# Reordering the two-sequence tail of a four-layer kernel on TensorE and VectorE

**Profile.** The page is one execution under the profiler, slowest core; times in us unless marked ns, Lnnn a source line. Parts: engine busy times, 40 slices in busy tenths (PEclk is TensorE's granted clock), DMA queues, the critical chain, the costliest instruction groups (busy, mean ns, idle before and its releaser), DMA issues.

```text
span 1830.3 us, 26593 instructions
## 1 busy us (share of the span) xinstructions
PE 1796.1 (98%) x9470; PEld 1396.7 (76%) x9470; DVE 1334.4 (73%) x1839; ACT 1152.2 (63%) x2376; POOL 766.3 (42%) x689
## 2 busy tenths in 40 slices
PE   6999999999999999999999999999999999999998
PEld 5788887777777777777777777777777777777644
DVE  6476547697869676977687769776977787778655
ACT  3353447677667766767686758676867686766422
POOL 4511233355235634552465336434643464333232
PEclk9999999999999999999999999999999999999999
DMA  4244442344244424442343234323432343333001
GB/s 141 71 125 122 146 135 93 128 132 144 70 133 133 139 71 131 144 134 81 116 155 121 87 115 156 115 87 127 150 110 88 126 160 100 105 103 126 35 1 46
DMA packets 172643, 206.00 MB, mean 113 GB/s; under 512 B 11617, under 2 KB 116449, under 8 KB 172386
## 3 DMA queue, kind: packets, MB, share of 16 engines
q1 hardware_dynamic: 172514, 204.32, 35.4%
HBM read 200.35 MB, written 3.93 MB: 112 GB/s over the span
## 4 chain that ended last, share of the span: by engine, by line
PE 93%; DVE 4%; ACT 1%; issue 1%; DMA 0%; SPq 0%; POOL 0%; DVEq 0%; ACTq 0%
PE PS L1376 24%; PE PS L1386 18%; PE PS L1432 18%; PE PS L1419 10%; PE PS L1347 8%; PE PS L1358 4%; PE PS L1397 3%; PE PS L1521 1%; PE PS L1407 1%; DVE acc L1031 1%; PE PS L1443 1%; PE PS L1538 1%; PE PS L1529 1%; PE PS L1553 1%; DMA xb_raw<-up_wT_in 0%
## 5 line engine op out<-in xcount | busy, mean ns | idle before, releaser
L1031 DVE SCALAR_TENSOR_TENSOR acc<-PS,par_all,acc 128x510 f32<-128x510 f32 (+2 forms) x480 | 356.6, 743 | 190.9 <-ACT acc L667 186.6
L687 ACT ACTIVATE E<-csb,bias_t 128x256 f32<-128x256 f32 (+1 forms) x1024 | 381.2, 449 | 83.0 <-PE PS L1419 83.0
L350 POOL TENSOR_TENSOR wo_lo<-wo_raw,wo_hi 128x512 fp32r<-128x512 f32 x128 | 165.4, 1292 | 479.6 <-ACT wo_hi L711 479.6
L1046 DVE TENSOR_TENSOR E<-E,cbm 128x768 f32<-128x768 f32 x256 | 292.9, 1155 | 0.0
L1376 PE MATMUL PS<-xn_hi,wx_hi 128*128 128x512 f32 x640 | 265.6, 415 | 3.5 <-DVE acc L1031 3.5
L1376 PE MATMUL PS<-xn_lo,wx_hi 128*128 128x512 f32 x640 | 250.7, 392 | 0.0
L1376 PE MATMUL PS<-xn_hi,wx_lo 128*128 128x512 f32 x640 | 249.8, 390 | 0.0
L368 POOL TENSOR_TENSOR sqsum<-sqsum,sq 128x512 f32<-128x512 f32 x112 | 150.5, 1344 | 186.8 <-ACT sq L706 186.8
L1386 PE MATMUL PS<-xn_hi,wg_hi 128*128 128x512 f32 x512 | 210.1, 410 | 0.0
L1432 PE MATMUL PS<-wo_hi,yn_hi 128*128 128x512 f32 x512 | 203.4, 397 | 0.8 <-DVE yn_lo L1065 0.8
L1386 PE MATMUL PS<-xn_hi,wg_lo 128*128 128x512 f32 x512 | 200.3, 391 | 0.0
(11 more groups left out here) (175 smaller groups left out, 3304.7 us busy)
## 6 DMA issues: line engine op xcount, KB each, us to landing
csb<-cs_rows SPq DMA_DIRECT2D x128, 768.0 KB, 5.1
wo_raw<-out_wT_in SPq DMA_DIRECT2D x128, 256.0 KB, 2.7
wx_raw<-in_wT_in SPq DMA_DIRECT2D x80, 256.0 KB, 2.9
wg_raw<-in_wT_in SPq DMA_DIRECT2D x64, 256.0 KB, 2.9
xb_raw<-gate_wT_in SPq DMA_DIRECT2D x28, 256.0 KB, 3.0
xb_raw<-up_wT_in SPq DMA_DIRECT2D x28, 256.0 KB, 3.3
dw_raw<-down_wT_in SPq DMA_DIRECT2D x28, 256.0 KB, 2.6
out<-total SPq DMA_DIRECT2D x8, 256.0 KB, 2.0
```

The costliest lines, as they stand in the source:

```text
L350: nc.gpsimd.tensor_tensor(lo, value, hi.bitcast(F32), ALU.subtract).then_inc(done, 1)
L687: a = nc.scalar.activation(E[:, c % 2, b, h, ROWS[s]], csb[:, c % 2, h, b, ROWS[s]], ACT.Exp, bias=bias_t[:, 4 * (d % 2) + 2 * b + s, GH * ...
L1031: nc.vector.scalar_tensor_tensor(out=dst, in0=by_batch(PS[:, BX, :])[:, :, 0:SEQ - k], scalar=tap_par(d, t, 3 - k), in1=dst, op0=ALU.mult, ...
L1046: nc.vector.tensor_tensor(E[:, c % 2, b], E[:, c % 2, b], m, ALU.mult).then_inc(S["sc_done"], 1)
```

**Old kernel.**

- time, median of 3 runs: 1832.33 us (1831.77 to 1834.64)
- profiled execution: time, span: 1832.09 us, 1830.3 us
- TensorE (PE) busy: 1796.1 us (98%)
- VectorE (DVE) busy: 1334.4 us (73%)
- ScalarE (ACT) busy: 1152.2 us (63%)
- GpSimd (POOL) busy: 766.3 us (42%)
- chain that ended last, share of the span: PE 93%, DVE 4%, ACT 1%, issue 1%

**Reference program.**

```python
xn = layernorm(x)                                # 4 x 256 x 512
h = xn @ Win.T + bin                             # as 2 x 512 x 512 -> width 64
for l in range(4):
    y = silu(layernorm(h) * ln1_w + ln1_b)
    h = h + sc_lin * sconv(y)                    # a complex geometric filter per channel
    y = layernorm(h) * ln2_w + ln2_b
    h = h + silu(y @ W1.T + b1) @ W2.T + b2      # 64 -> 256 -> 64
h = layernorm(h) * lnl_w + lnl_b
x = x + h @ Wout.T + bout + xn @ (W * mask).T    # last term: a masked 512 x 512 product
```

**Modification.** Four places are reordered; the arithmetic stays the same, and so do the lists of ScalarE and GpSimd.

- Drain: the 8 products of the columns b1 (`w1_all`) go ahead of `within`; those of `cmat` go ahead of the whole last output product; `square_sums` comes after two of its four tiles.
- Start: `linear(0, (3,))` goes behind `variance(1, 0)`; on VectorE `add_linear(0)` and `var_eps(0, 1)` change places.
- Loop: on VectorE the rotation and the first scan of group p go ahead of `normed(m)`, and the sum and the addition of group p ahead of `add_hidden(m)`. On TensorE `phase(p)` goes ahead of `down_l1(m)`; in the last turn `linear` part 2 goes behind `variance(m)`.
- Tail: `up(1, 3)` goes ahead of the first output tile, `linear` part 3 goes behind the last variance, and the output tiles are spread otherwise.

```diff
-            def phase_scans(x, l):
-                dve.wait_ge(C[x]["phase_step"], 5 * l + 1)
-                for r in range(2):
-                    nc.vector.tensor_tensor_scan(hu[:, x, r, :], ...
+            def phase_scans(x, l, r):
+                if r == 0:
+                    dve.wait_ge(C[x]["phase_step"], 5 * l + 1)
+                nc.vector.tensor_tensor_scan(hu[:, x, r, :], ...
...
             var_eps(1, 0)
+            var_eps(0, 1)
             add_linear(0)
-            var_eps(0, 1)
             for t in range(1, 2 * DEPTH):
                 p, m = t % 2, 1 - t % 2
                 normed(p, t - p)
+                phase_x(p, (t - p) // 2)
+                phase_scans(p, (t - p) // 2, 0)
                 normed(m, t - m)
-                phase_x(p, (t - p) // 2)
-                phase_scans(p, (t - p) // 2)
+                phase_scans(p, (t - p) // 2, 1)
                 phase_rows(p, (t - p) // 2)
+                phase_sum(p, (t - p) // 2)
+                add_phase(p, (t - p) // 2)
                 add_hidden(m, (t - m) // 2)
-                phase_sum(p, (t - p) // 2)
                 var_eps(m, t - m + 1)
-                add_phase(p, (t - p) // 2)
                 if t < 2 * DEPTH - 1:
                     add_linear(t)
                 var_eps(p, t - p + 1)
...
             add_output(1, 2)
             var_eps(1, 2 * DEPTH)
-            add_output(2, 4)
+            add_output(2, 3)
             add_linear(TT - 1)
             normed(1, 2 * DEPTH)
-            add_output(4, TT)
+            add_output(3, TT)
...
         @block.tensor
...
             out_product(e, CT - 3)
+            pe.wait_ge(S["xT_ready"], CT * (e + 1))
+            pe.wait_ge(S["w_loaded"], 80)
+            for l in range(DEPTH):
+                for f in range(2):
+                    a = mm(PS[:, VAR, 8 + 2 * l + f:9 + 2 * l + f], w1_all[0:64, l, f * 128:(f + 1) * 128], ...
+            a.then_inc(S["b1_mm"], 1)
             within(e, CT - 1)
             xn2_transposes(2)
             xn2_transposes(3)
             out_product(e, CT - 2)
-            out_product(e, CT - 1, range(1))
             pe.wait_ge(S["cmat_ready"], 1)
             mm(PS[:, VAR, 16:17], cmat[:], blp[:, 0:1], ...
...
             a.then_inc(S["b1_mm"], 1)
-            out_product(e, CT - 1, range(1, 2))
-            pe.wait_ge(S["w_loaded"], 80)
-            for l in range(DEPTH):
-                for f in range(2):
-                    a = mm(PS[:, VAR, 8 + 2 * l + f:9 + 2 * l + f], w1_all[0:64, l, f * 128:(f + 1) * 128], ...
-            a.then_inc(S["b1_mm"], 1)
-            out_product(e, CT - 1, range(2, 3))
+            out_product(e, CT - 1, range(2))
             pe.wait_ge(S["b1_added"], 2)
             square_sums(e, last=True)
-            out_product(e, CT - 1, range(3, 4))
+            out_product(e, CT - 1, range(2, 4))
...
             xn2_transposes(7)
-            linear(0, (3,))
...
             phase(0, 0)
             variance(1, 0)
+            linear(0, (3,))
             variance(0, 1)
...
                 up(m, (t - m) // 2)
                 linear(t, (1,))
+                phase(p, (t - p) // 2)
                 down_l1(m, (t - m) // 2)
-                linear(t, (2,))
+                if t < 2 * DEPTH - 1:
+                    linear(t, (2,))
                 variance(m, t - m + 1)
-                phase(p, (t - p) // 2)
-                if t < 2 * DEPTH - 1:
-                    linear(t, (3,))
+                linear(t, (3,) if t < 2 * DEPTH - 1 else (2,))
                 variance(p, t - p + 1)
                 spread(m, t - m + 1)
             spread(1, 2 * DEPTH - 1)
+            up(1, DEPTH - 1)
             pe.wait_ge(S["bt_ready"], 2)
             pe.wait_ge(C[0]["n_done"], 2 * DEPTH + 1)
             output(0, 1)
-            up(1, DEPTH - 1)
+            down_l1(1, DEPTH - 1)
+            output(1, 2)
+            variance(1, 2 * DEPTH)
+            output(2, 3)
             linear(TT - 1, (3,))
-            down_l1(1, DEPTH - 1)
-            output(1, 3)
-            variance(1, 2 * DEPTH)
+            spread(1, 2 * DEPTH)
             output(3, 4)
-            spread(1, 2 * DEPTH)
             pe.wait_ge(C[1]["n_done"], 2 * DEPTH + 1)
             output(4, TT)
```

More of the change, by code:

```diff
@@ L1200, in phase_x @@
                 nc.vector.tensor_tensor(hx[:, x], z, trig[:, :, l, :], ALU.mult).then_inc(C[x]["phase_step"], 1)
-            def phase_scans(x, l):
-                dve.wait_ge(C[x]["phase_step"], 5 * l + 1)
-                for r in range(2):
-                    nc.vector.tensor_tensor_scan(hu[:, x, r, :], geo[:, 8, l:l + 1].to_broadcast([128, SEQ]), hx[:, x, r, :], geo[:, 9 + r, l:l + 1], ALU.mult, ALU.add).then_inc(C[x]["phase_step"], 1)
+            def phase_scans(x, l, r):
+                if r == 0:
+                    dve.wait_ge(C[x]["phase_step"], 5 * l + 1)
+                nc.vector.tensor_tensor_scan(hu[:, x, r, :], geo[:, 8, l:l + 1].to_broadcast([128, SEQ]), hx[:, x, r, :], geo[:, 9 + r, l:l + 1], ALU.mult, ALU.add).then_inc(C[x]["phase_step"], 1)
             def phase_rows(x, l):
@@ L1266, in _ @@
             statistics(6, 8)
-            phase_scans(0, 0)
+            phase_scans(0, 0, 0)
+            phase_scans(0, 0, 1)
             normalize2(6)
@@ L1577, in _ @@
             out_product(e, CT - 3)
+            pe.wait_ge(S["xT_ready"], CT * (e + 1))
+            pe.wait_ge(S["w_loaded"], 80)
+            for l in range(DEPTH):
+                for f in range(2):
+                    a = mm(PS[:, VAR, 8 + 2 * l + f:9 + 2 * l + f], w1_all[0:64, l, f * 128:(f + 1) * 128], lpar_all[0:64, l, 8:9], start=True, stop=True, skip_group_check=True)
+            a.then_inc(S["b1_mm"], 1)
             within(e, CT - 1)
@@ L1587, in _ @@
             a.then_inc(S["b1_mm"], 1)
-            out_product(e, CT - 1, range(1, 2))
-            pe.wait_ge(S["w_loaded"], 80)
-            for l in range(DEPTH):
-                for f in range(2):
-                    a = mm(PS[:, VAR, 8 + 2 * l + f:9 + 2 * l + f], w1_all[0:64, l, f * 128:(f + 1) * 128], lpar_all[0:64, l, 8:9], start=True, stop=True, skip_group_check=True)
-            a.then_inc(S["b1_mm"], 1)
-            out_product(e, CT - 1, range(2, 3))
+            out_product(e, CT - 1, range(2))
             pe.wait_ge(S["b1_added"], 2)
             square_sums(e, last=True)
-            out_product(e, CT - 1, range(3, 4))
+            out_product(e, CT - 1, range(2, 4))
             pe.wait_ge(S["cen_step"], 3)
```

**Estimate beforehand.** The prediction took TensorE, working almost without a gap in the last 125 us, as the bound. Drain -2.3, first half -0.4, loop +4.7 and tail -1.9 made about +0.1 us: 1832.4 us, with alternatives near 1828 and 1841 us.

**After the run.** About level: a run takes 0.43% more time than it did.

The changed kernel took 1840.31 us (median of 6 runs, 1837.83 to 1845.26) against 1833.49 us for the kernel before in the same comparison (median of 6, 1831.04 to 1836.08). The ratio is 1.0043, with a 95% interval of 1.0032 to 1.0054 (the quotient of the two medians alone is 1.0037): slower by about 0.4%, where the prediction said no change. The profiled execution took 1839.53 us (span 1837.8 us).

The account below looks back on a forecast made before the run.

Parts of the forecast that it names:

- The scale moves behind the rotation and a scan: Loop: scale 0.88 us later, TensorE's idle ahead of the up product about 1.47 us, each half 0.78 us more, six 4.7 us.
- The rotation costs 0.69 us: Loop, VectorE: the rotation, now ahead of the scale, was taken at 0.69 us as read from the profile before.
- The longer idle might pull the clock down: Loop: clock at 0.50 nearly doubles the up product and following linear product, about 1.5 us in six halves, 1841 us; no chance given.
- Drain and first half gain 2.7 us: Drain gains 2.3 us by moving single-column bias products; in the first half a gap-filling linear product returns about 0.4 us.
- feared to bring the clock down behind them: Drain: the moved single-column bias products follow an idle and may pull TensorE's clock down there; no separate size given.
- The tail gains 1.9 us: Tail, up product to last outputs, 19.07 us: loses about 1.9 us as an output and a linear product leave the chain.
- a loop price repaid by drain and tail: Whole sum: six halves cost 4.7 us, against gains of 2.3, 0.4 and 1.9 us; about +0.1 us, no change.
- a clock that holds: Drain and tail: they gain more if TensorE's clock holds, giving a time near 1828 us; no chance given.

**Why the prediction was wrong.**

The prediction said no change, 1832.4 us; the median was 1840.31 us against 1833.49 us before, and the ratio 1.0043. A half, below, is one of the six turns of the loop from one up product on TensorE to the next. The scale (`normed`, VectorE, L1195) releases the up product. The rotation (`phase_x`, VectorE, L1200) is the first product of the phase half. The drain lies ahead of the loop, the tail behind it.

**Main cause.** The changed order delays the scale on VectorE that releases the up product, and TensorE, which bounds the loop, stands idle for 2.04 us in place of 0.59 us in each of six halves. The loop grew by 11.03 us (58.65 to 69.68 us), and drain and tail gave back about 6 us; the stretch ahead of the drain, where the code is the same, was 2.3 us longer in the profile. Putting the loop's old order back alone returned the loop to 58.64 us and the time to 0.9989 of the kernel before, although its profile shows the tail at a clock of 0.50 for 15.8 us. The 11.03 us split into three parts that the runs and the trace tell apart:

- 3.9 us is the order itself. With GpSimd's bias addition moved out of the way and the new order kept, the loop took 62.53 us.
- 3.8 us is the rotation, which ran in 1.33 us in place of 0.69 us: six times 11.06 - 10.42 us. In its new place it starts while GpSimd adds a bias row to an output tile; both inputs of either lie in SBUF.
- 3.3 us is TensorE's clock. In two of the six halves it was granted at 0.50 for a while after the idle, and each took 12.71 us in place of 11.06 us. This part is read from the trace of the changed kernel.

The Trainium skill ("SBUF — State Buffer", section "Who interferes with whom") says that a VectorE instruction with two SBUF inputs contends with a GpSimd instruction that reads SBUF. The Trainium skill ("SBUF — State Buffer", section "SBUF: two separate sides") says that of the two the one that starts first has the shared ports for the whole instruction, and that the other fully blocks. The trace agrees on who waits: the rotation, started 0.48 us into the addition of 1.26 us, ended 0.55 us behind it, and the addition kept its 1.26 us. The size falls a little short of a full block: held for the 0.78 us until the addition's end and then run in full, the rotation would have taken 0.78 + 0.69 = 1.47 us, an estimate, and it took 1.33 us. An instruction with one input in PSUM was not stretched: with the addition held, VectorE's addition of the phase product (`add_phase`) ran wholly inside it, from 1766.57 to 1766.99 us within 1765.85 to 1767.12 us, and kept its 0.42 us.

**Step by step.**

- *The scale moves behind the rotation and a scan, 0.88 us later, and a half costs 0.78 us more.* The mechanism was right. With the GpSimd addition out of the way the half took 10.42 us, 0.64 us more than before, and the idle was 1.40 us where 1.47 us had been reckoned.
- *The rotation costs 0.69 us.* This is the step that failed. The duration was read where the rotation came behind GpSimd's addition of a bias row, and was carried to a place where the two meet; the prediction had no term for GpSimd. It measured 1.33 us there, so the idle was 2.04 us and not 1.47 us, and an ordinary half cost 1.29 us more.
- *The longer idle might pull the clock down, 1.5 us in six halves, 1841 us.* This was named as the strongest way to a slower end, and it came in two of six halves at 1.65 us each. The prediction had the up product slow down too; it kept its 1.13 us there, and the linear product behind it, 1.99 us in one of the two, and the phase and down products grew. At about the idle that the prediction had reckoned with, the fall did not come: with 1.40 us of idle all six halves kept 1.00 in the one profile taken. With a second rotation in place of the meeting, which made the idle 1.87 us, two halves fell again. So this part follows from the failed step. That 1841 us stands so near the measured 1840.31 us is luck: it was reckoned as six halves at a low clock, and came as two such halves and six long rotations.
- *Drain and first half gain 2.7 us.* Measured 3.0 us in the first pair of profiles and 2.9 us in the second. The moved column products (8 in the code; the prediction's sixteen are the instructions that the profile counts for them) were feared to bring the clock down behind them. In one profile of the changed kernel it fell there, and `within` took 2.07 us in place of 1.52 us; in the other it took 1.52 us.
- *The tail gains 1.9 us.* Measured 2.85 us; the clock stayed at 1.00 there until the last products, where before it fell. This gain hangs on the clock: with the old loop and the new tail one profile had 0.50 for 15.8 us of it, and the tail took 30.8 us in place of 23.60 us; with the rotation made twice it took 29.9 us.

The sum that was predicted, a loop price repaid by drain and tail, is what the kernel with GpSimd's addition held shows in its profile: the loop 3.9 us longer, the tail 2.95 us shorter. Its median of 1833.54 us (ratio 0.9991, with an interval that includes 1) stands between two groups of five, near 1829 us and near 1836.5 us; the lower one is what the prediction named for a clock that holds, 1828 us. In the loop the changed kernel differs from that one by one meeting of two engines and what the idle behind it did to the clock.

What stays open: how many halves fall in an execution, and how often the tail does. Two profiles of the changed kernel had two such halves each and a tail at full clock; its six times range over 7.4 us, and the executions with the lowest mean clock (0.990 and 0.993) were the longest (1845.26 and 1844.32 us), but those were not profiled. More halves or a tail at a low clock would both lengthen them: of the six profiles with the new tail two had it at 0.50, and took 6 to 7 us more there. A kernel with the old loop and a tail that keeps its clock was not made.

**What to carry to other kernels.**

Before an instruction is moved to another place on its engine, look at what the other engines do in that stretch: a duration read from a row holds for the neighbours that it had there. A rotation of 0.69 us became 1.33 us for meeting an off-path GpSimd addition, and holding that addition by one wait brought the median from 1840.31 us to 1833.54 us. Where one engine is nearly full and runs two chains in turn, making one chain early makes the other late: with only the scale put back the idle moved ahead of another product, and the half was 10.90 us in place of 9.78 us.

**What the runs showed of the hardware.**

- A VectorE product of two tiles in SBUF (128x512) took 0.69 us alone and 1.33 us when it started 0.48 us into a GpSimd addition of 1.26 us, which kept its own length. A VectorE addition with one input in PSUM kept its 0.42 us inside the same GpSimd addition.
- In these profiles a longer idle of TensorE ahead of the up product cost more than its length: with 1.40 us none of six halves fell to a clock of 0.50, with 1.87 and 2.04 us two of six did, each for about 1.65 us more. Others with the same idle ahead did not fall.
- The clock makes stretches of the same code differ between executions. Of two profiles of the unchanged kernel one had a granted clock of 0.83 on average between 280 and 290 us and the other 1.00, and the first reached the drain 2.7 us later. Stages of two kernels are therefore compared from a marker of their own and not from the start of the span.
